# Transposes of gathered rows one to a slot, over three row buffers, with the gathers and fetches reordered

### What is the reference?

```python
e = jnp.stack([tbl_0[ids[:, 0]], ..., tbl_7[ids[:, 7]]], axis=1)      # (512, 8, 1024)
x_not = jnp.take(e, [2, 3], axis=1)
t = jnp.tanh(jax.nn.relu(x_not @ Wn1 + bn1) @ Wn2 + bn2)
iv = e.at[:, [2, 3], :].set(t)
def pair_fuse(pairs, W1, b1, W2, b2):
    v = jnp.concatenate([iv[:, pairs[:, 0]], iv[:, pairs[:, 1]]], axis=-1)
    return jax.nn.relu(v @ W1 + b1) @ W2 + b2
and_out = pair_fuse([[0, 1], [2, 3]], Wa1, ba1, Wa2, ba2)
or_out = pair_fuse([[4, 5]], Wo1, bo1, Wo2, bo2)
z = (and_out.sum(axis=1) + or_out.sum(axis=1) + rest) / count
h = jnp.maximum(jnp.concatenate([z, dense_ctx], axis=1) @ W_top1 + b_top1, 0.0)
y = jnp.maximum(h @ W_top2 + b_top2, 0.0) @ W_top3
```

### Which lines change?

The 24 transposes get a single order, TURNS: by side (elements 0 and 1, then 2 and 3), by half of the batch, then by element, and last elements 4 and 5. Three row buffers replace two. Each stage NOT1 and NOT2 has eight transposes, each in its own place among the weights' slots; AND has the last eight. GpSimd's gathers follow the new order, and its fetches are placed anew among them. A transpose waits, where it overwrites a unit's source, for that unit's low part.

```diff
+TURNS = tuple((2 * side + e, 2 * half + u) for side in range(2) for half in range(2) for e in range(2) for u in range(2)
+              ) + tuple((e, u) for e in (4, 5) for u in range(BT))
+ROWS_RING = 3
+LAST_UNIT_THERE = {0: 4, 4: 6, 8: 11, 12: 13, 16: 21, 20: 23}
+def turns_until(p, half):
+    return TURNS.index((p, 2 * half + 1)) + 1
...
-            def gather_unit(p, u):
-                if BT * p + u >= 2:
-                    pool.wait_ge(turned, BT * p + u - 1)
+            def gather_unit(n):
+                p, u = TURNS[n]
+                if n >= ROWS_RING:
+                    pool.wait_ge(turned, n - ROWS_RING + 1)
...
             def gather_not(p, n, done):
-                pool.wait_ge(turned, BT * p + 2 * half + 2)
+                pool.wait_ge(turned, turns_until(p, half))
                 pool.wait_ge(nt_out[n], 16)
...
-            for p in range(2):
-                for u in range(BT):
-                    gather_unit(p, u)
-            gather_unit(2, 0)
-            gather_unit(2, 1)
-            for p in range(2):
-                gather_not(p, C11, nt_a[C11])
-            gather_unit(2, 2)
-            gather_unit(2, 3)
-            gather_unit(3, 0)
-            gather_unit(3, 1)
-            for p in range(2):
-                gather_not(p, C22, nt_a[C22])
-            gather_unit(3, 2)
-            gather_unit(3, 3)
-            for p in range(2):
-                gather_not(p, C21, nt_a[C21])
-            for n in (C11, C21):
-                for p in range(2, 4):
-                    gather_not(p, n, nt_b[n])
-            for p in range(2):
-                gather_not(p, C12, nt_a[C12])
+            for n in range(12):
+                gather_unit(n)
+            gather_both(0, C11, nt_a[C11])
+            for n in range(12, 15):
+                gather_unit(n)
+            gather_both(1, C11, nt_b[C11])
+            gather_unit(15)
+            gather_unit(16)
+            gather_both(0, C22, nt_a[C22])
+            gather_both(0, C21, nt_a[C21])
+            gather_both(1, C21, nt_b[C21])
+            gather_unit(17)
+            gather_both(0, C12, nt_a[C12])
             for n in (C12, C22):
-                for p in range(2, 4):
-                    gather_not(p, n, nt_b[n])
-            for u in range(BT):
-                gather_unit(4, u)
-            gather_unit(5, 0)
-            gather_unit(5, 1)
+                gather_both(1, n, nt_b[n])
+            for n in range(18, 22):
+                gather_unit(n)
...
-            def turn(p, u):
-                dve.wait_ge(rows_in[u], rows_pair(p))
+            def turn(n):
+                p, u = TURNS[n]
+                dve.wait_ge(rows_in[n % 4], rows_pair(n))
+                if n in LAST_UNIT_THERE:
+                    dve.wait_ge(x_ready, LAST_UNIT_THERE[n] - 1)
...
             # VectorE, stages NOT1 and NOT2
+                n = 8 * stage
                 weight_sums(q + 6)
+                weight_lo(q + 6)
                 t3(stage, 0)
-                weight_lo(q + 6)
+                weight_lo(q + 7)
                 unit_lo(j + 4)
-                weight_lo(q + 7)
-                if stage == NOT2:
-                    turn(1, 3)
+                turn(n)
                 weight_sums(q + 8)
                 weight_lo(q + 8)
+                turn(n + 1)
                 weight_sums(q + 9)
                 weight_lo(q + 9)
                 unit_lo(j + 5)
+                turn(n + 2)
                 weight_lo(q + 10)
                 unit_lo(j + 6)
-                two(turn, 2 * stage, 0)
+                turn(n + 3)
                 weight_lo(q + 11)
                 two(add_c22, stage, 0)
+                turn(n + 4)
                 weight_sums(q + 12)
                 two(add_c22, stage, 1)
                 weight_lo(q + 12)
                 unit_lo(j + 7)
+                turn(n + 5)
                 weight_sums(q + 13)
-                two(turn, 2 * stage, 1)
                 weight_lo(q + 13)
+                turn(n + 6)
                 weight_lo(q + 14)
                 if stage == NOT1:
                     unit_lo(j + 8)
-                two(turn, 2 * stage + 1, 0)
+                turn(n + 7)
                 two(add_c12, stage, 0)
...
             # VectorE, start of AND
             two(add_c12, NOT2, 1)
-            turn(3, 2)
             weight_lo(q + 2)
-            turn(3, 3)
             weight_lo(q + 3)
             unit_lo(j + 1)
```

More of the change, by code:

```diff
@@ L184 @@
 ROWS_AT = KEEP_AT + 16384
-A_AT = ROWS_AT + 8192
+A_AT = ROWS_AT + ROWS_RING * H * 4
 B_AT = A_AT + 32768
@@ L228, in build @@
         keep = over("keep", [P, 4, CHUNK], KEEP_AT)
-        rows = over("rows", [P, 2, H], ROWS_AT)
+        rows = over("rows", [P, ROWS_RING, H], ROWS_AT)
         x_raw = over("x_raw", [P, 4, 4 * B], A_AT)
@@ L399, in build, with rows_pair @@
         block_ctx = ctx.enter_context(nc.Block())
-        def rows_pair(p):
-            return 16 * PER_UNIT * (p + 1)
+        def rows_pair(n):
+            return 16 * PER_UNIT * (n // 4 + 1)
         def rows_rest(field):
-            return rows_pair(PAIR_ELEMENTS - 1) + 16 * (field + 1)
+            return rows_pair(len(TURNS) - 1) + 16 * (field + 1)
         def loaded(engine, n):
@@ L460, in gather_rows @@
                     bounds_check=ROWS - 1, oob_is_err=False).then_inc(done, 16)
-            def gather_unit(p, u):
-                if BT * p + u >= 2:
-                    pool.wait_ge(turned, BT * p + u - 1)
-                dst = rows[:, u % 2, :].rearrange("p (g w) -> p g w", w=QW)
+            def gather_unit(n):
+                p, u = TURNS[n]
+                if n >= ROWS_RING:
+                    pool.wait_ge(turned, n - ROWS_RING + 1)
+                dst = rows[:, n % ROWS_RING, :].rearrange("p (g w) -> p g w", w=QW)
                 for i in range(PER_UNIT):
@@ L471, in gather_unit @@
                         in_offset=bass.IndirectOffsetOnAxis(ap=pair_index[:, p, g:g + 1], axis=0),
-                        bounds_check=ROWS * QUARTERS - 1, oob_is_err=False).then_inc(rows_in[u], 16)
+                        bounds_check=ROWS * QUARTERS - 1, oob_is_err=False).then_inc(rows_in[n % 4], 16)
             def gather_not(p, n, done):
                 mu, half = n // 2, n % 2
-                pool.wait_ge(turned, BT * p + 2 * half + 2)
+                pool.wait_ge(turned, turns_until(p, half))
                 pool.wait_ge(nt_out[n], 16)
@@ L491, in _, with gather_both @@
             pool.wait_ge(index_done, 1)
-            for p in range(2):
-                for u in range(BT):
-                    gather_unit(p, u)
-            gather_unit(2, 0)
-            gather_unit(2, 1)
-            for p in range(2):
-                gather_not(p, C11, nt_a[C11])
-            gather_unit(2, 2)
-            gather_unit(2, 3)
-            gather_unit(3, 0)
-            gather_unit(3, 1)
-            for p in range(2):
-                gather_not(p, C22, nt_a[C22])
-            gather_unit(3, 2)
-            gather_unit(3, 3)
-            for p in range(2):
-                gather_not(p, C21, nt_a[C21])
-            for n in (C11, C21):
-                for p in range(2, 4):
-                    gather_not(p, n, nt_b[n])
-            for p in range(2):
-                gather_not(p, C12, nt_a[C12])
-            for n in (C12, C22):
-                for p in range(2, 4):
-                    gather_not(p, n, nt_b[n])
-            for u in range(BT):
-                gather_unit(4, u)
-            gather_unit(5, 0)
-            gather_unit(5, 1)
+            def gather_both(side, n, done):
+                for e in range(2):
+                    gather_not(2 * side + e, n, done)
+            for n in range(12):
[11 more added lines that the diff above has]
+            gather_both(0, C12, nt_a[C12])
+            for n in (C12, C22):
+                gather_both(1, n, nt_b[n])
+            for n in range(18, 22):
+                gather_unit(n)
             for mu in range(2):
@@ L524, in _ @@
                     gather_not(4, 2 * mu + half, nt_or[mu])
-            gather_unit(5, 2)
-            gather_unit(5, 3)
+            gather_unit(22)
+            gather_unit(23)
             for mu in range(2):
@@ L1012, in pair_sum @@
                 nc.vector.tensor_tensor(dst, first, second, ALU.add).then_inc(paired, 1)
-            def turn(p, u):
-                dve.wait_ge(rows_in[u], rows_pair(p))
+            def turn(n):
[3 more added lines that the diff above has]
+                    dve.wait_ge(x_ready, LAST_UNIT_THERE[n] - 1)
                 nc.vector.transpose(
                     out=element(p, u // 2)[:, :, (u % 2) * P:(u % 2) * P + P].rearrange("p k (g c) -> p g k c", c=SQ),
-                    in_=rows[:, u % 2, :].rearrange("p (g k c) -> p g k c", g=PER_UNIT, c=SQ)).then_inc(turned, 1)
+                    in_=rows[:, n % ROWS_RING, :].rearrange("p (g k c) -> p g k c", g=PER_UNIT, c=SQ)).then_inc(turned, 1)
             for q in range(W_SLOTS):
@@ L1034, in _ @@
```

(15 more changed lines are left out.)

### Where does the old version spend its time?

The page is one execution under the profiler, slowest core; times in us unless marked ns, Lnnn a source line. Parts: engine busy times, 40 slices in busy tenths (PEclk is TensorE's granted clock), DMA queues, the critical chain, the costliest instruction groups (busy, mean ns, idle before and its releaser), DMA issues.

```text
span 573.1 us, 6187 instructions
## 1 busy us (share of the span) xinstructions
PE 534.6 (93%) x2352; PEld 440.6 (77%) x2352; DVE 395.6 (69%) x364; ACT 235.7 (41%) x280; POOL 227.7 (40%) x183
## 2 busy tenths in 40 slices
PE   4899999699998929999999959999999999999998
PEld 4787788588887718878887848788888888888886
DVE  7468797489895547697957756788898553986531
ACT  3656765265662334433436334444124622121132
POOL 4710048731577788700005885443785060000000
PEclk8799999989999969999999979999999999999999
DMA  7861553045766456543446434243329697333000
GB/s 237 306 237 68 174 191 104 24 160 202 243 205 235 160 183 209 183 144 127 148 146 202 156 116 151 75 126 102 118 80 327 248 336 183 112 108 110 2 0 0
DMA packets 33117, 89.38 MB, mean 156 GB/s; under 512 B 11232, under 2 KB 11360, under 8 KB 33088
## 3 DMA queue, kind: packets, MB, share of 16 engines
q1 hardware_dynamic: 15984, 57.26, 29.8%
q0 software_dynamic: 14592, 23.12, 12.9%
q10 hardware_dynamic: 2512, 8.61, 3.9%
HBM read 107.81 MB, written 4.20 MB: 195 GB/s over the span
## 4 chain that ended last, share of the span: by engine, by line
PE 70%; DVE 9%; issue 7%; DMA 6%; ACT 4%; POOL 3%; POOLq 0%; ACTq 0%; DVEq 0%
PE gemm L1301 23%; PE gemm L1303 23%; PE gemm L1302 23%; DMA rows<-tables,pair_index 4%; ACT bop L564 3%; POOL rows L469 2%; DVE bop L961 2%; DVE w_lo L951 2%; PE gemm L1308 1%; DVE el_a L1017 1%; DMA not_rows<-tables,not_index 1%; ACT w_hi L558 1%; DMA el_a<-nt_rows,nt_index 1%; DVE el_b L1017 1%; DVE keep L947 1%
## 5 line engine op out<-in xcount | busy, mean ns | idle before, releaser
L1301 PE MATMUL gemm<-bop,w_hi 128*128 128x512 f32 x576 | 228.5, 397 | 26.9 <-DVE w_lo L951 14.9
L1302 PE MATMUL gemm<-bop,w_hi 128*128 128x512 f32 x576 | 226.3, 393 | 0.0
L1303 PE MATMUL gemm<-bop,w_lo 128*128 128x512 f32 x576 | 226.3, 393 | 0.0
L469 POOL DMA_INDIRECT rows<-tables,pair_index x96 | 125.0, 1302 | 167.9 <-DVE el_a L1017 138.3
L1301 PEld LDWEIGHTS gemm<-bop,w_hi 128*128 128x128 f32 x576 | 109.6, 190 | 53.8 <-DVE w_lo L951 18.7
L558 ACT ACTIVATE w_hi<-w_raw 128x1024 fp32r<-128x1024 f32 x77 | 81.1, 1058 | 162.9 <-PE gemm L1301 133.8
L951 DVE TENSOR_TENSOR w_lo<-w_raw,w_hi 128x1024 fp32r<-128x1024 f32 x77 | 93.7, 1218 | 58.3 <-ACT w_hi L558 58.3
L1303 PEld LDWEIGHTS gemm<-bop,w_lo 128*128 128x128 f32 x576 | 109.4, 190 | 23.2
L1302 PEld LDWEIGHTS gemm<-bop,w_hi 128*128 128x128 f32 x576 | 109.7, 191 | 22.4
L457 POOL DMA_INDIRECT rest_in<-tables,rest_index x32 | 47.9, 1498 | 37.6 <-DVE rest_acc L1187 13.0
L558 ACT ACTIVATE w_hi<-keep 128x1024 fp32r<-128x1024 f32 x16 | 17.0, 1060 | 62.5 <-DVE keep L942 41.6
(11 more groups left out here) (146 smaller groups left out, 584.9 us busy)
## 6 DMA issues: line engine op xcount, KB each, us to landing
w_raw<-weights SPq DMA_DIRECT2D x109, 512.0 KB, 3.3
nt_again<-nt_rows ACTq DMA_DIRECT2D x4, 1024.0 KB, 10.2
nt_rows<-nt_even ACTq DMA_DIRECT2D x2, 1024.0 KB, 5.5
nt_rows<-nt_odd ACTq DMA_DIRECT2D x2, 1024.0 KB, 4.4
rest_in<-rest_acc POOLq DMA_DIRECT2D x16, 128.0 KB, 10.6
rows<-tables,pair_index POOLq DMA_INDIRECT x96
rest_in<-tables,rest_index POOLq DMA_INDIRECT x32
el_a<-nt_rows,nt_index POOLq DMA_INDIRECT x16, 3.8
```

Source lines behind the costliest of these rows:

```text
L469: nc.gpsimd.indirect_dma_start(out=dst[:, i, :], out_offset=None, in_=row_quarters, in_offset=bass.IndirectOffsetOnAxis(ap=pair_index[:, p ...
L1301: first = nc.tensor.matmul(bank, wh, high, start=start, stop=False, skip_group_check=goes_on)
L1302: nc.tensor.matmul(bank, wh, low, start=False, stop=False, skip_group_check=goes_on)
L1303: return first, nc.tensor.matmul(bank, wl, high, start=False, stop=stop, skip_group_check=goes_on)
```

### What were the times without the change?

| | before |
|---|---|
| median of 3 runs | 576.47 us (573.93 to 576.76) |
| profiled execution, its own time | 574.91 us |
| its span | 573.1 us |
| TensorE busy | 534.6 us, 93% |
| VectorE busy | 395.6 us, 69% |
| GpSimd busy | 227.7 us, 40% |
| mean granted TensorE clock | 0.97 of full |

### What happened to the run time?

The kernel now needs 2.4% more time.

The changed kernel took 591.01 us (median, 588.92 to 593.12), the kernel before beside it 576.62 us (573.93 to 582.27). The ratio is 1.0237, with a 95% interval of 1.0151 to 1.0322: 14.4 us slower. In the two later measurements the kernel before took 576.01 and 576.93 us, so kernels measured at different times are compared directly.

A forecast was written before the change was run, and what follows sets the result against it. The prediction took TensorE, busy 93% of the span, as the bound, with only its idle time within reach. Gains of 9 + 11 + 2 less 2 gave 20 us, so 556.5 us, range 549 to 567.

The forecast's parts named there:

- TensorE's idle time comes from VectorE's waits for rows: TensorE idled 14.9 us and 11.5 us for low parts that VectorE made late, its transposes blocked waiting for gathered rows.
- Of the 14.9 us of waits for a weight's low part 11 come back: TensorE's seven waits for weights' low parts: 11 of 14.9 us regained, the rest being start-up and short handovers.
- Spreading the transposes and a third buffer do away with most waits for rows: VectorE's waits of 23.2 and 16.5 us: one transpose a slot and gathers three units ahead should shorten TensorE's pauses.
- The start of AND gives 9 us, since the fetch of its block is issued some 15 us sooner: TensorE's 11.5 us wait at AND's start: earlier fetch leaves 2.5 us for copy and subtraction, a gain of 9.
- 2 us from shorter spells of slow matmuls: On TensorE, shorter pauses spare some 2 us of matmuls that take 0.63 us after a pause, 0.39 before it.
- 2 us for new waits: Cost of 2 us: eight instead of six transposes in NOT1, and NOT2's last gathers queued behind fetches.
- The rival, fetches that hold GpSimd until their store lands, ending near 582 us: Fetches between gathers hold GpSimd, rows come late, VectorE waits mid-stage; near 582 us; chance given for any slower result 0.04.

### Why was the prediction wrong?

The main cause of the 14.4 us loss is the order of VectorE's program; the gathers are too slow in both kernels. The change put transposes ahead of weight sums, and around T3 (a difference of two operand blocks, t3 in the diff) it put the low part of slot 6 ahead of T3 and that of slot 7 ahead of a unit's low part. With the transposes moved behind the sums and the former order around T3, and with the new order of rows, the third buffer and the new places of the fetches kept, the kernel took 567.67 us in place of 591.01, below the 576.93 of the kernel before beside it. With hardly a wait for rows left (three of a unit's four gathers left out), the changed kernel took 554.75 us, the kernel before 543.67, and the changed kernel with both orders mended 543.36.

The prediction, point by point:

- *TensorE's idle time comes from VectorE's waits for rows.* Right that rows are behind it, and more so than the 26.4 us of waits it was built on: with three of four gathers left out, the kernel before became 32.3 us faster. A part of this is GpSimd's fetches, which queue behind the gathers.
- *Of the 14.9 us of waits for a weight's low part 11 come back.* This is the step that failed first. The waits rose to 29.4 us. The sum had a term for transposes as such, but none for what stands behind a transpose in VectorE's program. A transpose that waits between a weight's sum and its low part delays the low part alone; one that waits ahead of the sum also delays the sum (1.2 us) and ScalarE's copy (1.06 us), and whatever ScalarE has behind that copy. Moving twelve transposes behind their sums alone gave back 12.4 us. The swap around T3 stood in the diff and got no term; putting the former order back alone gave 9.6 us.
- *Spreading the transposes and a third buffer do away with most waits for rows.* Wrong in size. VectorE's waits for rows went from 39.7 to 33.5 us. A unit's four gathers take 6.9 us on GpSimd, (1.43 + 0.30) x 4, and one transpose a slot asks for a unit every 5.44 us. Nor is the spread even: the eight transposes of a stage stand between the low parts of its slots 7 and 15, and the one that stood early in NOT2, behind the low part of slot 3, is gone. There GpSimd, three units ahead, stood idle for 29.07 us (until 156.77), and from then on it issued without a pause over 0.31 us until past the start of AND.
- *The start of AND gives 9 us, since the fetch of its block is issued some 15 us sooner.* This failed too. TensorE's one wait there fell from 11.5 to 5.7 us, but only because TensorE came 14.2 us later; the fetch was issued 6.5 us later than before (209.78 against 203.28). In GpSimd's program it stands behind 17 units of gathers, before behind 16, so it could come sooner only if the gathers did. With both orders mended it was issued 6.6 us sooner than before, and TensorE still waited 10.3 us, because the data came 9.9 us after the issue in place of 4.0. The sum had no term for this.
- *2 us from shorter spells of slow matmuls.* Not seen: TensorE's busy time rose from 534.6 to 539.7 us, at a mean granted clock of 0.973 after 0.970.
- *2 us for new waits.* Far too small, since it counted only VectorE's time in NOT1 and the gathers of NOT2, and not the changed order.
- *The rival, fetches that hold GpSimd until their store lands, ending near 582 us.* This was not what happened: in the changed kernel no instruction of GpSimd waited for a store. Such a wait shows with one gather of four (6.88 us), and there it follows from a late sum: with both orders mended and the same fetches the longest was 0.9 us, and the slots at the start of AND lost 0.5 us in place of 8.0.

With its orders mended the change was worth 9.3 us, half of the 20 that were forecast, and not at the start of AND; the orders it came with cost 23.3. How the 11.1 us that remain with one gather of four divide between the two orders was not measured separately. By the slots (24 matmuls with one weight, 5.44 us undisturbed), the changed kernel with one gather of four lost 5.0 us more than the kernel before with the same cut from slot 6 to slot 25, that is in NOT1 and NOT2, mainly around T3, and 7.5 us more at the start of AND.

### What carries over to other kernels?

In a program that an engine works through in order, ask of each instruction that may wait what stands behind it, and put it where the shortest chain follows: behind an instruction that starts another engine's work, not ahead of it. Compare the rate at which a spread asks for data with the rate at which the supplier delivers; a deeper ring puts a shortage of rate off and does not mend it. Ask of a transfer that can be issued sooner whether it also lands sooner. Price every moved line of a reordering diff, above all those that the change's description does not mention.

### What did the runs show of the hardware?

GpSimd's time to issue one gather went with what VectorE did meanwhile. The timeline of the changed kernel, at a busy and at an idle place of VectorE:

```profile
80.93 1.18 DVE L959 TENSOR_TENSOR w_lo<-w_raw,w_hi 128x1024 fp32r<-128x1024 f32 x1
81.03 1.96 POOL L485 DMA_INDIRECT rows<-tables,pair_index  x1 [0.30 <-issue]
...
111.53 1.00 POOL L485 DMA_INDIRECT rows<-tables,pair_index  x1 [0.30 <-issue]
112.74 1.25 DVE L1028 STREAM_TRANSPOSE el_a<-rows 128x1024 f32<-128x1024 f32 x1 [3.69 <-DMA rows<-tables,pair_index]
```

In the changed kernel the 39 gathers of table rows that overlapped none of VectorE's subtractions and sums of two tensors in SBUF took 1.00 us on average and none over 1.02; the 57 that overlapped one took 1.72 on average. In the kernel before, 47 took 1.00 and 49 took 1.59. In the changed kernel the 7 that lay under transposes for over 80% of their time took 1.00, and so did 5 under sums that read one tensor of TensorE's output. So gathers were slowest where VectorE's program was dense. That VectorE's instructions are the reason is an inference from this overlap; no run isolates it. The Trainium skill, page "GPSIMD Engine Reference", section "1. Specifications", says that GpSimd shares its SBUF interfaces with VectorE and contends with instructions that have two SBUF inputs. The traces agree: 1.72 us beside such instructions, 1.00 without them.
